# Seven quarter products in place of eight for the relation weights of a graph layer

**Profiler page.** One profiled execution on the slowest core, in us unless ns is written; L12 is line 12 of the kernel. 1 busy time (PEld: TensorE's weight loads), 2 busy tenths in 40 slices (PEclk: granted clock), 3 DMA queues, 4 the chain that ended last, 5 costly groups with the idle time before them and its releaser, 6 DMA issues. The chain is left out here.

```text
span 2471.2 us, 32009 instructions
## 1 busy us (share of the span) xinstructions
PE 2406.4 (97%) x13496; PEld 1928.8 (78%) x13496; DVE 932.4 (38%) x1528; ACT 674.7 (27%) x873; POOL 790.6 (32%) x651
## 2 busy tenths in 40 slices
PE   7999999999999999999999999998998999999998
PEld 5877777777777777788888777776776877777777
DVE  6352222222100111434445665653464663533223
ACT  2211111111111111233444433337551121322111
POOL 0037777200077670222223433324431520001000
PEclk9999999999999999999999999999999999999999
DMA  8323333322222223466677777764629742422202
GB/s 241 111 81 82 82 78 98 105 80 77 79 82 81 82 86 128 140 202 221 219 222 231 220 243 243 234 181 108 191 67 216 184 132 81 126 81 84 76 5 75
DMA packets 158169, 330.89 MB, mean 134 GB/s; under 512 B 46216, under 2 KB 83225, under 8 KB 153798
## 3 DMA queue, kind: packets, MB, share of 16 engines
q1 hardware_dynamic: 116100, 219.01, 30.4%
q0 software_dynamic: 41792, 109.53, 15.2%
q10 hardware_dynamic: 130, 0.27, 0.0%
HBM read 235.11 MB, written 93.42 MB: 133 GB/s over the span
## 5 line engine op out<-in xcount | busy, mean ns | idle before, releaser
L45 PE MATMUL p_ring<-p_whi,p_xT_hi 128*125 128x512 f32 x1760 | 703.7, 400 | 5.1 <-DVE p_wlo L425 4.1
L46 PE MATMUL p_ring<-p_wlo,p_xT_hi 128*125 128x512 f32 x1760 | 694.4, 395 | 0.0
L47 PE MATMUL p_ring<-p_whi,p_xT_lo 128*125 128x512 f32 x1760 | 693.6, 394 | 0.0
L45 PEld LDWEIGHTS p_ring<-p_whi,p_xT_hi 128*125 128x125 f32 x1760 | 327.0, 186 | 83.4 <-issue 3.9
L47 PEld LDWEIGHTS p_ring<-p_whi,p_xT_lo 128*125 128x125 f32 x1760 | 327.1, 186 | 83.1
L46 PEld LDWEIGHTS p_ring<-p_wlo,p_xT_hi 128*125 128x125 f32 x1760 | 326.8, 186 | 77.2
L483 POOL DMA_INDIRECT p_grow<-mid_y,slot_row x180 | 218.9, 1216 | 502.2 <-PE p_ps_t L856 463.9
L425 DVE TENSOR_TENSOR p_wlo<-p_raw,p_whi 128x1024 fp32r<-128x1024 f32 x104 | 127.1, 1224 | 516.6 <-ACT p_whi L421 516.6
L520 ACT ACTIVATE p_stage<-p_ring 125x512 f32<-125x512 f32 x160 | 95.7, 598 | 734.0 <-PE p_ring L47 734.0
L721 DVE SCALAR_TENSOR_TENSOR p_glo<-p_grow,slot_rc,p_ghi 128x1024 fp32r<-128x1024 f32 x180 | 230.5, 1281 | 131.6 <-ACT p_ghi L530 131.2
L530 ACT ACTIVATE p_ghi<-p_grow,slot_rc 128x1024 fp32r<-128x1024 f32 x180 | 201.3, 1146 | 265.5 <-PE p_ps_t L856 163.6
(11 more groups left out here) (209 smaller groups left out, 2718.3 us busy)
## 6 DMA issues: line engine op xcount, KB each, us to landing
p_raw<-in_w SPq DMA_DIRECT2D x25, 2048.0 KB, 9.5
mid_y<-p_stage SPq DMA_DIRECT2D x160, 240.0 KB
raw<-in_w SPq DMA_DIRECT2D x8, 2048.0 KB, 8.4
mid_tm<-p_stage SPq DMA_DIRECT2D x60, 240.0 KB
a_qk<-mid_qkT SPq DMA_DIRECT2D x20, 512.0 KB, 5.5
mid_qkT<-p_stage SPq DMA_DIRECT2D x64, 125.0 KB
a_v<-mid_tm SPq DMA_DIRECT2D x80, 64.0 KB, 2.4
mid_attnT<-a_att SPq DMA_DIRECT2D x10, 512.0 KB, 3.4
```

The source lines that it names most:

```text
L45: nc.tensor.matmul(out, a[0], b[0], start=first, stop=False)
L46: nc.tensor.matmul(out, a[0], b[1], start=False, stop=False)
L47: return nc.tensor.matmul(out, a[1], b[0], start=False, stop=last)
```

**Starting point.**

| what | value |
|---|---|
| time, median of 3 runs | 2473.65 us (2471.59 to 2477.91) |
| the profiled execution's own time | 2472.99 us |
| its span | 2471.2 us |
| granted TensorE clock, mean share of full speed | 0.994 |
| TensorE matmul busy | 2406.4 us (97%) |
| VectorE busy | 932.4 us (38%) |
| ScalarE busy | 674.7 us (27%) |
| GpSimd busy | 790.6 us (32%) |

**Task.**

```python
xn = layernorm(x)
# graph layer
u = xn @ root + bias
for r in range(R):
    mask = (edge_type == r)
    sums = segment_sum(xn[src] * mask, dst)
    u = u + (sums / max(cnt(mask, dst), 1)) @ weight[r]
z = concat([u, xn]) @ w_gate + b_gate
x2 = x + tanh(u) * z + xn * (1 - z) + mix(xn)      # mix: q, k, v, relu features, softmax over heads, Wo
out = x2 + lstm(layernorm(x2))                      # one step: three gates of 1,024 columns
```

**Patch.** The eight relation products are computed by Strassen's scheme with seven products of quarters (each 125 token rows by 512 columns, four blocks of 128 features deep). A pair of token tiles is the left matrix, its two tiles and two feature halves being the four quarters; a weight's four quarters are the right one. The weights go by twice: first with three pairs (six tiles), then with two pairs (four tiles), so there are 16 passes over a weight. Per pass VectorE forms two sums and GpSimd two differences of weight quarters, each in two pieces of 128x1024; ScalarE and VectorE split the seven right operands. VectorE adds each product from PSUM to running sums in SBUF (ScalarE copies the first). The sums of the token quarters are formed by VectorE when the tiles are turned; for the last four tiles they go by device memory. The edge sort is divided into steps between the products, and GpSimd's scatters and fetches are dealt out by pass, behind the differences of that pass. The root product, which was taken after the relations, still follows them, and the turned tokens are loaded back for it. The normalised rows are no longer stored; the update phase makes them again from x.

```diff
+    def __init__(self):
+        self.n = 2 * R
+        self.pairs = [3] * R + [2] * R
...
+        SORT_AT, BASE_AT, SCAN_AT, COUNT_AT, RC_AT = 18, 23, 25, 26, 66
+        JOBS = EJ // 4
+        def jobs_at(q):
+            return range(*(max(0, min(JOBS, 3 * (j - COUNT_AT) // 2)) for j in (q, q + 1)))
+        SCATTERS = {4: 20, 5: 45, 6: 45, 7: 45, 8: 25}
+        FETCHES = {m: 24 for m in range(9, 2 * R)}
+        assert sum(SCATTERS.values()) == EJ and sum(FETCHES.values()) < NC
...
+            load_x(0)
+            load_blk(0, B11)
+            load_x(1)
+            load_blk(0, B21)
+            load_x(2)
+            load_blk(0, B12)
+            load_x(3)
+            load_blk(0, B22)
...
+        SOURCES = (blk[B11], blk[B21], tsum, blk[B12], blk[B11], blk[B21], blk[B22])
+        def operand_hi(act, q):
+            m, i = divmod(q, 7)
+            if q >= 2:
+                act.wait_ge(gemm_done, qr.all_done(*divmod(q - 2, 7)))
+            for c in range(2):
+                if i in (0, 1, 6) and c == 0:
+                    act.wait_ge(blk_landed[{0: B11, 1: B21, 6: B22}[i]], 16 * (m + 1))
+                elif i == 2:
+                    act.wait_ge(t_sums, 4 * m + 2 * c + 2)
+                elif i in (3, 5):
+                    act.wait_ge(t_diffs, 4 * m + (0 if i == 3 else 2) + c + 1)
+                act.activation(t_hi[q % 2][:, 2 * c:2 * c + 2, :], SOURCES[i][:, 2 * c:2 * c + 2, :], ACT.Copy
+                               ).then_inc(w_hi, 1)
+        def operand_lo(dve, q):
+            i = q % 7
+            for c in range(2):
+                dve.wait_ge(w_hi, 2 * q + c + 1)
+                dve.tensor_tensor(t_lo[q % 2][:, 2 * c:2 * c + 2, :], SOURCES[i][:, 2 * c:2 * c + 2, :],
+                                  t_hi[q % 2][:, 2 * c:2 * c + 2, :].bitcast(F32), ALU.subtract).then_inc(w_lo, 1)
+        NORMALISE_AT = {(0, 4): 4, (1, 5): 5}
+        TURN_AT = {(0, 6): 6, (1, 1): 7, (1, 6): 8, (2, 1): 9}
...
+            def differences(m):
+                for c in range(2):
+                    pool.wait_ge(t_sums, 4 * m + 2 * c + 2)
+                    pool.tensor_tensor(blk[B12][:, 2 * c:2 * c + 2, :], blk[B22][:, 2 * c:2 * c + 2, :],
+                                       blk[B12][:, 2 * c:2 * c + 2, :], ALU.subtract).then_inc(t_diffs, 1)
+                pool.wait_ge(w_lo, 2 * (7 * m + 1) + 2)
+                for c in range(2):
+                    pool.tensor_tensor(blk[B21][:, 2 * c:2 * c + 2, :], blk[B21][:, 2 * c:2 * c + 2, :],
+                                       tsum[:, 2 * c:2 * c + 2, :], ALU.subtract).then_inc(t_diffs, 1)
+            def scatter(j):
                 pool.indirect_dma_start(out=table_mid, out_offset=bass.IndirectOffsetOnAxis(place[:, j:j + 1], 0),
                                         in_=entry[:, j, :], in_offset=None).then_inc(table_moved, 16)
-            pool.wait_ge(table_moved, SCATTERED)
-            pool.dma_start(table_in[:, :, :], table_mid[0:SLOTS, :].rearrange("(p c) e -> p c e", p=P)
-                           ).then_inc(table_moved, 16)
-            pool.wait_ge(rc_ready, 1)
-            pool.dma_start(rc_mid.rearrange("(p b) o -> p (b o)", p=TT), k["rc"][:, :]).then_inc(rc_stored, 16)
-            pool.wait_ge(rc_stored, 16)
-            pool.wait_ge(slots_ready, 1)
-            for c in range(NC):
+            def fetch(c):
                 pool.indirect_dma_start(out=k["slot_rc"][:, c:c + 1], out_offset=None, in_=rc_mid,
                                         in_offset=bass.IndirectOffsetOnAxis(k["slot_key"][:, c:c + 1], 0)
                                         ).then_inc(rc_landed, 16)
-            for s in range(4):
-                pool.wait_ge(stored[s], 32 * (2 * R * NT // 4))
+            scattered, fetched = 0, 0
+            for m in range(qr.n):
+                differences(m)
+                if m == 3:
+                    pool.wait_ge(table_made, EMPTY_MADE)
+                    pool.dma_start(table_mid[0:SLOTS, :].rearrange("(p c) e -> p c e", p=P), table_empty[:, :, :]
+                                   ).then_inc(table_moved, 16)
+                    pool.iota(spare[:, :], [[1, EJ]], base=SLOTS, channel_multiplier=EJ,
+                              allow_small_or_imprecise_dtypes=True).then_inc(spare_ready, 1)
+                if m == 4:
+                    pool.wait_ge(table_moved, EMPTY_STORED)
+                    pool.wait_ge(table_made, ENTRIES_MADE)
+                for j in range(SCATTERS.get(m, 0)):
+                    scatter(scattered)
+                    scattered += 1
+                if m == 8:
+                    pool.wait_ge(table_moved, SCATTERED)
+                    pool.dma_start(table_in[:, :, :], table_mid[0:SLOTS, :].rearrange("(p c) e -> p c e", p=P)
+                                   ).then_inc(table_moved, 16)
+                if m == 9:
+                    pool.wait_ge(rc_ready, 1)
+                    pool.dma_start(rc_mid.rearrange("(p b) o -> p (b o)", p=TT), k["rc"][:, :]).then_inc(rc_stored, 16)
+                    pool.wait_ge(rc_stored, 16)
+                    pool.wait_ge(slots_ready, 1)
+                for c in range(FETCHES.get(m, 0)):
+                    fetch(fetched)
+                    fetched += 1
+            for c in range(fetched, NC):
+                fetch(c)
...
+                p, first = t // 2, 8 * (t // 2) + (0 if t % 2 == 0 else 2)
+                if t % 2 == 1:
+                    dve.wait_ge(tr_done, t + 1)
+                    wait_held_free(dve, t, sums=True)
+                    s3, s2, s1, s4 = (sum_cell(p, j)[1][:, 1, :] for j in range(4))
+                    x11, x12 = (cell_of(t - 1, h)[0][:, :, :].bitcast(F32) for h in range(2))
+                    dve.wait_ge(xT_hi_ready, first + 2)
+                    dve.wait_ge(xT_lo_ready, 8 * p + 2)
+                    ch.link(dve.tensor_tensor(s3, x11[:, 0, :], x11[:, 1, :], ALU.add))
+                    dve.tensor_tensor(s3, s3, turned[:, 0, :], ALU.subtract).then_inc(s_sums, 1)
+                    dve.wait_ge(s_sums, 4 * p + 1)
+                    dve.tensor_tensor(s2, turned[:, 1, :], s3, ALU.subtract).then_inc(s_sums, 1)
+                for h in range(2):
+                    dve.wait_ge(xT_hi_ready, first + h + 1)
+                    cell = cell_of(t, h)[0]
+                    dve.tensor_tensor(cell[:, 1, :], turned[:, h, :], cell[:, 0, :].bitcast(F32), ALU.subtract
+                                      ).then_inc(xT_lo_ready, 1)
+                if t % 2 == 1:
+                    dve.wait_ge(s_sums, 4 * p + 2)
+                    ch.add(dve.tensor_tensor(s1, x11[:, 0, :], x11[:, 1, :], ALU.add))
+                    ch.link(dve.tensor_tensor(s4, x12[:, 0, :], x12[:, 1, :], ALU.add))
+                    dve.tensor_tensor(s1, s2, s1, ALU.add).then_inc(s_sums, 1)
+                    dve.tensor_tensor(s4, s4, s2, ALU.subtract).then_inc(s_sums, 1)
+                    for j in range(4):
+                        dve.wait_ge(xT_hi_ready, 8 * p + 4 + j + 1)
+                        cell, plain_sum = sum_cell(p, j)
+                        dve.tensor_tensor(cell[:, 1, :], plain_sum[:, 1, :], cell[:, 0, :].bitcast(F32), ALU.subtract
+                                          ).then_inc(xT_lo_ready, 1)
+            def sums(m):
+                for j in (B12, B22):
+                    dve.wait_ge(blk_landed[j], 16 * (m + 1))
+                dve.wait_ge(w_lo, 2 * 7 * m + 2)
+                if m >= 1:
+                    dve.wait_ge(t_diffs, 4 * m)
+                for c in range(2):
+                    sl = slice(2 * c, 2 * c + 2)
+                    dve.tensor_tensor(blk[B11][:, sl, :], blk[B12][:, sl, :], blk[B11][:, sl, :], ALU.subtract).then_inc(t_sums, 1)
+                    dve.wait_ge(t_sums, 4 * m + 2 * c + 1)
+                    dve.tensor_tensor(tsum[:, sl, :], blk[B22][:, sl, :], blk[B11][:, sl, :], ALU.subtract).then_inc(t_sums, 1)
+            def add(out, m, i, p, term):
+                if i in (1, 2):
+                    dve.wait_ge(act_evac, qr.act(m, p))
+                return dve.tensor_tensor(out, bank(qr.done(m, i, p) - 1), term, ALU.add).then_inc(dve_evac, 1)
+            def combine(m, i, p):
+                dve.wait_ge(gemm_done, qr.done(m, i, p))
+                u, v = usum[p][:, :], vsum[p][0:TT, :]
+                if i in (1, 4):
+                    use = qr.stage(m, 0 if i == 1 else 1, p)
+                    wait_quarter_stage_free(dve, use)
+                    y = stage[use % RS][0:TT, :]
+                if i == 1:
+                    add(y, m, i, p, u)
+                elif i == 2:
+                    add(u, m, i, p, u)
+                elif i == 3:
+                    dve.wait_ge(dve_evac, qr.dve(m, 1, p))
+                    if m >= 1:
+                        dve.wait_ge(usum_stored, 64 * qr.before[m])
+                    add(v, m, i, p, u)
+                elif i == 4:
+                    dve.wait_ge(dve_evac, qr.dve(m, 2, p))
```

(239 more changed lines are left out.)

603 lines of the change are left out of this document (335 added, 268 removed).

**Estimate beforehand.** TensorE was taken to bound the relation products, with GpSimd's queue making it wait. From 2473.65 us, less 111 for matmuls, plus 37 for the start and 127 for the queue gave 2527; 3 for the update made 2530, range 2485 to 2580.

**Effect.** The edit cost 5.9% of the run time.

The changed kernel takes 2622.41 us against 2474.14 us for the kernel before on the same chip: ratio 1.0593, 95% interval 1.0567 to 1.0619. It is slower by 148 us. The forecast was slower, 2530 us with a range to 2580; the time lies 92 us above it and outside the range.

What follows compares the result with a forecast made beforehand.

Steps and rivals of the forecast that it cites:

- 480 matmuls less, 111 us: Relation products on TensorE: 3,360 matmuls instead of 3,840, at 0.232 us each, save 111 us.
- The start loses about 37 us: First weight: product 2, counted from 0, waits for VectorE to prepare six tiles, starting near 86 us; about 37 us lost.
- GpSimd's queue costs 127 us: Relation products: weight differences wait behind scatters and fetches in GpSimd's queue; terms 67, 15, 13, 13 and 19, together 127 us.
- The rival, that gaps between transfers vanish and the queue costs 50 us: GpSimd's queue: without transfer gaps, differences slip into slack, costing about 50 us; time 2453 us; faster by over 0.3% given 0.15.
- VectorE, some 50 of 58.5 us, stays under TensorE.: Relation products, three-pair passes: VectorE has some 50 us of work per 58.5 us weight, so it does not bound TensorE.
- 3 us for rows normalised again: Update phase: normalising rows again adds 3 us.

**Why the forecast had the side right and the size wrong.**

The main cause of the slowdown is GpSimd, in two ways: the weight differences stand in its queue behind the indirect transfers, and its tensor operations hold up VectorE's. Both were taken out. The changed kernel takes 2622 us. Without the 180 scatters and 180 fetches between the weight differences it takes 2492 us, 130 us less. With the differences moved to VectorE as well it takes 2427 us, 65 us less again. These two kernels were run once each, and their edge sums are not the reference's. The last one is 45 us faster than the 2472 us of before, so the seven products for eight do pay.

How the 195 us are shared out depends on the order. With the differences moved first, the complete kernel gains 119 us, and taking the transfers out then gives another 77. The trace of the changed kernel shows why: both burdens meet in the same waits, as told below.

- *480 matmuls less, 111 us.* Right. The 16 passes over a weight are counted from 0 here. In the kernel with both burdens out, five of the eight with three pairs took 58.5 to 61.5 us and the others 69 to 71, and those with two pairs 39.2 to 40.2, where 58.5 and 39 were forecast.
- *The start loses about 37 us, the third product coming at 86 us.* Right: it comes at 85.1 us, and TensorE is busy for 33.5 of the first 86 us where it was busy for 69.9.
- *GpSimd's queue costs 127 us.* Right as a mechanism, and near in size partly by luck. The differences did wait behind the scatters and fetches, and the fourth product of eight passes came 6 to 29 us late, 143 us in all. But in each of the eight a low part (VectorE's half of the split of a right operand) took 6.8 us in place of 1.22, which is 45 of the 143 us and is not the queue. The terms moved as well: 45 scatters took 79 us and not 71 (1.76 us each), so that those passes took 85 to 89 us from one fourth product to the next, not 81. The first scatter came at 410 us, at the end of pass 4, as forecast.
- *The rival, that gaps between transfers vanish and the queue costs 50 us.* Out: the scatters came further apart than before, 1.76 us against 1.59, not closer.
- *"VectorE, some 50 of 58.5 us, stays under TensorE."* This is the step that failed. As a sum it holds: with both burdens out VectorE is busy for 380 of the 450 us from 400 to 850 us, and TensorE is full. But it added up durations that VectorE and GpSimd had each shown alone. In the changed kernel both work at once on SBUF operands, and a VectorE operation with two operands in SBUF stands while a GpSimd tensor operation runs: the low part of 1.22 us took up to 6.8 us. VectorE's additions with one operand in PSUM kept their 0.68 us. In the kernels without the transfers this cost 65 us: TensorE's waits behind the first 86 us are 59 us with the differences on GpSimd and 15 with them on VectorE, and its matmuls run at the lower clock for 59 and for 28 us. It is there before any scatter too: passes 1 to 4 take 276 us together in the changed kernel and 260 with the differences on VectorE. The Trainium skill, "SBUF — State Buffer", section "SBUF: two separate sides", has VectorE and GpSimd share a pair of ports as an exclusive lock, taken by a VectorE operation with two SBUF inputs against a GpSimd operation that reads SBUF. The trace agrees that such operations exclude each other, 1.22 us against 6.8. GpSimd's own longer duration (2.3 us for a difference against 1.22 on VectorE) was not separated from this by a run, but 42 of those 59 us are waits for operands that VectorE makes without a result of GpSimd's from the same pass.
- *The clock was not in the sum.* It stood at nothing without a reason. The granted clock was 0.73 in the first 86 us and 0.85 from 400 to 850 us, against 1.00 in the kernel before. Matmuls ran for 93 us at the lower level, 1.2 GHz of 2.4, and half of that, 47 us, is lost. The stretches follow TensorE's stands and go with them.
- *3 us for rows normalised again.* Nothing was seen: the time behind the relation products is 1534 us against 1535.

TensorE's own time in the changed kernel adds up. The relation products end 149 us later than before, at 1085 us and not at 936, although 111 us of matmuls are gone, so 260 us were lost: 36 at the start, 177 in waits behind it (TensorE is busy for 822 of the 999 us from 86 to 1085 us, and was busy throughout before), and 47 to the clock. The forecast had 37, 127 and nothing. So the missing 92 us are 50 of waits and 47 of clock, less 1 at the start and the 3 for the update, within rounding. Of the 177 us of waits, 45 are the eight low parts, and 34 stand in places where no wait was forecast.

With both burdens out 66 of the 111 us are still lost: 35 at the start, 14 to the clock (28 us of matmuls at the lower level), 15 in waits of up to 3.8 us behind the start; some 2 us were not traced.

Two whole kernels show the size of what is left. With the differences on VectorE alone the time was 2504 us, as VectorE then stood 75 us for the scattered table; with the table read 14 products later it was 2486 us, 0.5% over the kernel before, as the fetches then held up the first edge sum by 41 us. GpSimd's 360 transfers take 607 us after the table is made at about 391 us, and the shortened products end near 905. That the sort could be made earlier, as it was before the change (first scatter at 161 us), was not tried.

**What to carry to other kernels.**

Before work is dealt out between the steps of a pipeline by the duration of one instruction, take the distance between starts (1.76 us, not 1.19), add all that stands in the same queue, and ask what on the critical path is behind it: one short operation in a slow in-order queue makes the whole queue critical. Do not place elementwise SBUF work on GpSimd beside a VectorE that is near the critical path: four differences of 2.3 us per pass cost more there than on VectorE, which took over 64 operations of 1.22 us, 78 us of work. The kernel became 119 us faster, and VectorE's busy time even fell, from 1479 to 1454 us, as its operations no longer stood. A saving in matmuls is worth only what the engines that feed TensorE, and the side work hidden behind it, can follow.

**What the runs showed of the hardware.**

- A VectorE operation can stand for several GpSimd operations in a row, not for one: from 446.3 us to about 452 it stood through the end of one difference and two more behind it, and ran when GpSimd's next work was a transfer. All eight low parts of 6.8 us stood through two more differences in this way. In the kernel without the transfers the two engines took turns instead, and no low part took over 3.4 us. It goes both ways: the differences took 2.3 us each with VectorE idle and up to 3.4 us beside its operations.
- GpSimd's indirect transfers slow down beside VectorE operations with two operands in SBUF. In the kernel before, 11 of the 180 scatters took over 1.5 us, and all 11 overlap a low part of VectorE's; of the other 169 only 10 do. For the fetches it is 16 of 16 and 21 of 164. So the spacing grows with that work: the same 180 scatters came every 1.59 us in the kernel before, and every 1.77 and 1.86 us in the two complete kernels with the differences on VectorE, where GpSimd did nothing else and 49 and 67 scatters took over 1.5 us, each of them beside such an operation. The median duration stayed at 1.19 us while single ones took 2.2. The Trainium skill, "Perfetto Trace Analysis", section "GPSIMD Engine Instruction", advises timing GpSimd by the spacing of starts and not by the reported duration, and this trace agrees.
- After a stand of 20 us TensorE came back at the lower of its two levels, 1.2 GHz of 2.4 (granted clock 0.50 from 453.3 to 459 us): the matmuls of the kernel after start 0.43 us apart until 458.96 us, then 0.23.

```profile
454.70 0.63 PE L45 MATMUL p_ring<-p_t_hi,p_cell 128*125 128x512 f32 x1
455.12 0.63 PE L46 MATMUL p_ring<-p_t_lo,p_cell 128*125 128x512 f32 x1
...
459.49 0.39 PE L45 MATMUL p_ring<-p_t_hi,p_cell 128*125 128x512 f32 x1
459.72 0.39 PE L46 MATMUL p_ring<-p_t_lo,p_cell 128*125 128x512 f32 x1
```
